# A vision tower on eight cores: query and key spreading as one masked VectorE product, two-batch norm statistics, and new instruction orders

### Which function is being tuned?

```python
h = gelu(patches(x) @ tok_weight + tok_bias)        # 82 tokens x 64 per image; patch 64 x 25, stride 12
h = h + relu_attn(layernorm(h))                     # one head of 64, causal, relu / row count instead of softmax
h = h + moe6(layernorm(h))                          # 6 experts of three layers, top 2, router with a hidden layer
h = h + rope_attn(layernorm(h))                     # causal softmax, rope on the last 16 of 64 dimensions
h = h + moe8(layernorm(h))                          # 8 experts of two layers, gelu, top 2
# layernorm: (x - mean) / sqrt(var + 1e-5), over the 64 features, without scale or shift
```

### What was edited?

`q0` and `k1` are no longer cleared by GpSimd and filled by ScalarE. VectorE writes each whole tile in one product: the bank, broadcast over the two image slots, times a mask `halves` of ones and zeros (for keys of the scale and zeros), which comes in with the early pack. ScalarE keeps the copy of the rope queries. A statistics instruction now reads two images with their features interleaved (even positions one image, odd ones the other), so its two halves are the means and squared deviations of two images, and the combining steps shrink to one. `warm_until` and the early `keep_warm` leave TensorE's list, short `keep_warm` calls appear later in it, GpSimd clears the blank tile first, and the orders of all engines are new.

```diff
+        "halves": np.kron(np.eye(2), np.ones((D, 1)))[:, [0, 1, 0, 1]].astype(np.float32) * np.array([1.0, 1.0, SCALE, SCALE], np.float32),
...
-PACK_EARLY = [("ra_raw", (4, D)), ("relu_mask", (L,))]
+PACK_EARLY = [("ra_raw", (4, D)), ("halves", (4,)), ("relu_mask", (L,))]
...
         h = per_quarter("h", [L, Q, D])
-        stats = [per_quarter(f"stats{i}_", [L, Q, 6]) for i in range(4)]
...
+
+        def batch_stats(i, c):
+
+            both_batches = stats[i][c][:].rearrange("p j (s k) -> p (j s) k", k=3)
+            return both_batches[:, :, 1], both_batches[:, :, 2]
 
         with nc.Block() as block:
...
                 def clear_tiles():
-                    for t in (*q0, *k1, *cp[0], *cp[1]):
+                    for t in (*cp[0], *cp[1]):
...
                         pool.wait_ge(powered, 1)
                     pool.wait_ge(spread_known[i], c + 1)
...
                 preps = [prepare(0), prepare(1)]
+                clear_blank()
                 clear_weights()
-                clear_blank()
                 clear_tiles()
                 root(0, 0)
                 root(0, 1)
+                root(1, 0)
+                go(preps[0], 6)
...
 
-                def copy_apart(dst, src):
-                    for s in (0, 1):
-                        rows = slice(s * D, (s + 1) * D)
-                        ins = act.activation(dst[rows, :, s, :], src[rows].rearrange("p (j l) -> p j l", l=L), ACT.Copy)
-                    return ins
-
-                def ra_copy_q(c):
-                    act.wait_ge(tiles_cleared, N_TILES)
-                    act.wait_ge(ra_q_done, c + 1)
-                    copy_apart(q0[c], ra_xqo[:, 0:QCOLS]).then_inc(ra_q_ready, 1)
...
 
-                def copy_qk(c):
-
+                def copy_q(c):
                     act.wait_ge(qk_done, c + 1)
-                    act.activation(q1[c][:], sa_front[:, 0:QCOLS], ACT.Copy)
-                    for s in (0, 1):
-                        rows = slice(s * D, (s + 1) * D)
-                        ins = act.activation(k1[c][rows, :, s, :], sa_front[rows, QCOLS:2 * QCOLS].rearrange("p (j l) -> p j l", l=L), ACT.Copy, scale=SCALE)
-                    ins.then_inc(qk_ready, 1)
+                    act.activation(q1[c][:], sa_front[:, 0:QCOLS], ACT.Copy).then_inc(q_copied, 1)
 
...
                 def sa_project_v(c):
-                    pe.wait_ge(qk_ready, c + 1)
+                    pe.wait_ge(q_copied, c + 1)
...
                     pe.wait_ge(rounded16, 2)
-                    pe.wait_ge(qk_ready, c + 1)
+                    pe.wait_ge(q_copied, c + 1)
...
                 warm_up()
-                taps(0, 0, 4)
-                keep_warm(8, 3)
-                taps(0, 4, 13)
+                taps(0, 0, 13)
                 taps(1, 0, 2)
                 multiply_first()
                 turn_patches(0)
-                taps(1, 2, 13)
-                taps(2, 0, 1)
+                taps(1, 2, 12)
                 multiply_second()
                 ra_turn(0)
+                taps(2, 0, 2)
+                taps(1, 12, 13)
+                taps(2, 2, 3)
+                ra_query(0)
+                ra_value(0)
                 turn_patches(1)
...
-                ra_score(1)
-                layer1(0, 0, 1, 3)
-                ra_mix(1)
-                warm_until(2, 20, 26)
+                layer1(0, 0, 0, 2)
                 ra_turn(2)
+                layer1(0, 0, 2, 3)
...
+                logits(1, 1)
+                layer1(1, 1, 0, 1)
                 sa_project_v(2)
-                sa_score(2)
-                logits(1, 1)
-                layer1(1, 1, 0, 2)
+                keep_warm(3, 1)
+                turn_p(2)
+                keep_warm(5, 1)
+                sa_mix(2)
                 sa_turn(3)
-                turn_p(2)
+                keep_warm(3, 1)
                 sa_project(3)
-                sa_mix(2)
+                layer1(1, 1, 1, 2)
                 turn_combine(1, 0)
                 place(3)
                 layer1(1, 1, 2, 3)
+                spread(1, 0, 0, 1)
+                turn_experts(3, 2)
...
+                sa_project_v(3)
+                logits(1, 2)
+                sum_bias(1, 0)
+                sum_pair(1, 0, 0)
+                keep_warm(1, 1)
+                turn_p(3)
                 layer1(1, 1, 3, 4)
-                sa_project_v(3)
-                spread(1, 0, 1, 3)
-                keep_warm(2, 4)
-                turn_experts(3, 2)
-                keep_warm(1, 4)
-                turn_p(3)
...
                     n = Chain(dve, ln_chain[i][c])
-                    st = stats[i][c]
-                    mean, rstd, var, d, q, w = (small_ln[i][c][:, t, :] for t in range(6))
-                    half = D // 2
+                    mean, m2 = batch_stats(i, c)
+                    rstd, var = (small_ln[i][c][:, t, :] for t in range(2))
 
                     dve.wait_ge(added[i - 1] if i else stored, c + 1)
-                    for b in range(Q):
-                        ins = dve.bn_stats(st[:, b, :], h[c][:, b, :])
+                    for j in range(QPAIR):
+                        ins = dve.bn_stats(stats[i][c][:, j, :], h[c][:, 2 * j:2 * j + 2, :].rearrange("p b d -> p d b"))
                     n.mark(ins)
                     yield
                     n.settle()
-                    dve.scalar_tensor_tensor(q, st[:, :, 2], EPS * D, st[:, :, 5], ALU.add, ALU.add)
-                    n.mark(dve.tensor_tensor(d, st[:, :, 1], st[:, :, 4], ALU.subtract))
-                    yield
-                    n.settle()
-                    dve.scalar_tensor_tensor(mean, d, -0.5, st[:, :, 1], ALU.mult, ALU.add)
-                    n.mark(dve.scalar_tensor_tensor(w, d, half * half / D / D, d, ALU.mult, ALU.mult))
-                    yield
-                    n.settle()
-                    dve.scalar_tensor_tensor(var, q, 1.0 / D, w, ALU.mult, ALU.add).then_inc(spread_known[i], 1)
+                    dve.tensor_scalar(var, m2, 1.0 / D, EPS, ALU.mult, ALU.add).then_inc(spread_known[i], 1)
                     yield
                     if i >= 2:
                         dve.wait_ge(x_turned[i - 2], c + 1)
...
                     dve.tensor_tensor(h[c][:], images(ra_xqo), h[c][:], ALU.add).then_inc(added[0], 1)
+
+                def spread_apart(dst, src, mask):
+
+                    return dve.tensor_tensor(dst[:], src.rearrange("p (j l) -> p j l", l=L).unsqueeze(2).broadcast_to([128, QPAIR, 2, L]),
+                                             mask.unsqueeze(1).unsqueeze(3).broadcast_to([128, QPAIR, 2, L]), ALU.mult)
+
+                def ra_spread_q(c):
+                    dve.wait_ge(ra_q_done, c + 1)
+                    spread_apart(q0[c], ra_xqo[:, 0:QCOLS], P["halves"][:, 0:2]).then_inc(ra_q_ready, 1)
+
+                def sa_spread_k(c):
+                    dve.wait_ge(q_copied, c + 1)
+                    spread_apart(k1[c], sa_front[:, QCOLS:2 * QCOLS], P["halves"][:, 2:4]).then_inc(k_spread, 1)
...
                 routes = [[route(c) for c in range(NQ)], [route_last(c) for c in range(NQ)]]
-                go(norm[0][0], 6)
+                go(norm[0][0], 4)
+                ra_spread_q(0)
                 go(norm[0][1], 2)
                 weigh_scores(0)
-                go(norm[0][1], 2)
                 ra_add(0)
-                go(norm[1][0], 3)
-                go(norm[0][1], 1)
                 go(norm[1][0], 2)
                 go(norm[0][1], 1)
                 go(norm[1][0], 1)
-                go(norm[0][2], 4)
-                go(routes[0][0], 2)
-                go(norm[0][2], 1)
+                go(norm[0][1], 1)
+                go(norm[1][0], 1)
+                go(norm[0][2], 2)
+                ra_spread_q(1)
+                weigh_scores(1)
+                go(norm[0][2], 2)
+                ra_add(1)
+                go(routes[0][0], 3)
+                go(norm[1][1], 1)
                 go(routes[0][0], 1)
+                go(norm[1][1], 1)
                 go(norm[0][3], 1)
...
                 weigh(1, 2, 1, 2)
-                go(routes[1][3], 4)
+                go(routes[1][3], 3)
+                residual(1, 1)
                 weigh(1, 2, 2, 4)
-                residual(1, 1)
-                weigh(1, 3, 0, 2)
+                weigh(1, 3, 0, 4)
                 residual(1, 2)
-                weigh(1, 3, 2, 4)
                 residual(1, 3)
 
...
```

More of the change, by code:

```diff
@@ L209, in build @@
         h = per_quarter("h", [L, Q, D])
-        stats = [per_quarter(f"stats{i}_", [L, Q, 6]) for i in range(4)]
+        stats = [per_quarter(f"stats{i}_", [L, QPAIR, 6]) for i in range(4)]
         small_ln = [per_quarter(f"ln{i}_", [L, 6, Q]) for i in range(4)]
@@ L443, in _ @@
                 root(1, 3)
+                go(preps[1], 1)
                 root(2, 1)
                 root(3, 0)
-                add_input(0)
                 root(2, 2)
                 root(3, 1)
+                go(preps[1], 2)
+                add_input(0)
```

(204 more changed lines are left out.)

247 lines of the change are left out of this document (92 added, 155 removed).

### What does the profiler show before the change?

How to read it: one execution, slowest core, us unless ns; L and a number is a source line. 1 busy time by engine, 2 the same in 40 slices (tenths; PEclk the granted TensorE clock), 3 DMA queues, 4 the chain that set the end, 5 groups by cost and what they waited for, 6 DMA issues and landing times.

```text
span 109.0 us, 3009 instructions; the slowest of 8 cores (106.1 to 109.0 us)
## 1 busy us (share of the span) xinstructions
PE 98.7 (91%) x1051; PEld 79.5 (73%) x1051; DVE 75.0 (69%) x424; ACT 58.8 (54%) x175; POOL 35.7 (33%) x77
## 2 busy tenths in 40 slices
PE   3939999999999999999999899999989999899940
PEld 3926789778986877676776667888977688697830
DVE  0000005137839999999999999798999989899810
ACT  5000013530169878557877748887989996553200
POOL 8980001206956097304203132404300943200000
PEclk9999999999999999999999999999999999999999
DMA  2989999996000000000000000000000000000010
GB/s 38 261 207 283 250 330 271 343 326 250 17 0 3 6 6 0 0 6 0 3 6 0 0 0 0 6 3 0 0 6 0 0 0 3 15 25 0 23 41 28
DMA packets 2223, 7.51 MB, mean 69 GB/s; under 512 B 216, under 2 KB 800, under 8 KB 2208
## 3 DMA queue, kind: packets, MB, share of 16 engines
q1 hardware_dynamic: 2208, 7.32, 22.6%
HBM read 6.99 MB, written 0.34 MB: 67 GB/s over the span
## 4 chain that ended last, share of the span: by engine, by line
PE 69%; DVE 13%; DMA 6%; ACT 4%; issue 3%; POOL 1%; DVEq 0%
PE bank L758 16%; DMA head<-head_dram 6%; PE bank L859 6%; PE bank L938 5%; PE bank L911 4%; PE bank L855 3%; PE bank L709 3%; PE bank L773 3%; PE bank L874 3%; PE bank L799 3%; PE bank L935 2%; PE bank L968 2%; PE bank L806 2%; PE bank L792 2%; ACT h L546 2%
## 5 line engine op out<-in xcount | busy, mean ns | idle before, releaser
L416 POOL TENSOR_TENSOR ln<-ln,power 82x4 f32<-82x4 f32 x16 | 17.4, 1089 | 55.1 <-DVE ln L1231 54.9
L1219 DVE BATCH_NORM_STATS2 stats<-h 82x6 f32<-82x64 f32 x64 | 9.6, 209 | 20.4 <-ACT h L496 20.2
L1391 DVE TENSOR_TENSOR h<-bank,h 128x328 f32<-128x328 f32 x28 | 13.4, 490 | 0.6 <-PE bank L911 0.5
L492 ACT ACTIVATE patches<-bank,first 128x164 f32<-128x164 f32 x4 | 1.6, 398 | 22.0 <-PE bank L758 21.9
L758 PE MATMUL bank<-image,head 128*64 128x164 f32 x156 | 12.3, 306 | 0.0
L859 PE MATMUL bank<-xt,moe_pack 128*128 128x164 f32 x64 | 11.9, 314 | 0.3 <-ACT h L548 0.3
L758 PEld LDWEIGHTS bank<-image,head 128*64 128x64 f32 x156 | 10.4, 136 | 0.9 <-issue 0.8
L859 PEld LDWEIGHTS bank<-xt,moe_pack 128*128 128x128 f32 x64 | 9.3, 191 | 0.5 <-ACT h L548 0.5
L548 ACT ACTIVATE h<-bank,moe_pack 128x328 f32<-128x328 f32 x16 | 8.3, 532 | 1.7 <-PE bank L859 1.7
L1239 DVE TENSOR_TENSOR xn<-xn,ln 82x256 f32<-82x256 f32 x16 | 7.3, 456 | 2.7 <-POOL ln L416 2.1
L938 PE MATMUL bank<-h,moe_pack 128*64 128x164 f32 x96 | 8.8, 314 | 0.0
(11 more groups left out here) (164 smaller groups left out, 225.7 us busy)
## 6 DMA issues: line engine op xcount, KB each, us to landing
image<-image_dram SPq DMA_DIRECT2D x6, 504.0 KB, 13.4
moe_pack<-moe_dram SPq DMA_DIRECT2D x1, 975.5 KB, 19.8
moe_pack<-moe_dram SPq DMA_DIRECT2D x1, 796.5 KB, 17.1
head<-head_dram SPq DMA_DIRECT2D x1, 728.0 KB, 7.0
head<-head_dram SPq DMA_DIRECT2D x1, 696.0 KB, 8.7
late<-late_dram SPq DMA_DIRECT2D x1, 370.0 KB, 18.0
out_dram<-result SPq DMA_DIRECT2D x4, 82.0 KB
early<-early_dram SPq DMA_DIRECT2D x1, 169.0 KB, 9.8
```

The lines of the kernel that those rows point to most:

```text
L416: pool.tensor_tensor(small_ln[i][c][:, 1, :], small_ln[i][c][:, 2, :], power[0:L, 0:1].broadcast_to([L, Q]), ALU.pow).then_inc(rooted[i], 1)
L1219: ins = dve.bn_stats(st[:, b, :], h[c][:, b, :])
L1391: dve.tensor_tensor(hidden[:], both_images(second_bank[n % 2]), hidden[:], ALU.mult).then_inc(hm_ready[i], 1)
```

### How fast was the old version?

| | |
|---|---|
| time, median of 3 | 109.77 us (109.58 to 110.87) |
| the profiled execution | 110.74 us, span of its slowest core (1) 109.0 us, other cores 106.1 to 107.9 us |
| TensorE products busy | 98.7 us (91%), 1051 instructions |
| VectorE busy | 75.0 us (69%), 424 instructions |
| ScalarE busy | 58.8 us (54%), 175 instructions |
| GpSimd busy | 35.7 us (33%), 77 instructions |
| chain that ended last | PE 69%, DVE 13%, DMA 6%, ACT 4%, issue 3%, POOL 1% |
| five small steps of a norm (L1223, L1224, L1227, L1228, L1231), x16 each | 2.7, 2.5, 2.6, 2.4, 2.6 us |
| ScalarE half-copies for `q0` (L506) and `k1` (L562), x8 each | 2.4 and 2.4 us |

### Faster or slower?

Run time went down by 0.74%.

| | time, median | ratio to before (95%) | span of the slowest core |
|---|---|---|---|
| before | 109.87 us (20 runs) | 1 | 109.0 us |
| after | 109.28 us (20 runs) | 0.9926 (0.9897 to 0.9955) | 107.7 us |

The change is worth 0.7%, by the ratio about 0.8 us, where 2.9 us were forecast.

What follows compares the result with a forecast made beforehand. The prediction took TensorE and, almost as hard, VectorE to bound the kernel from 34 to 98 us. It summed 0.8 (norm), 1.8 and 0.3 (filler) to 2.9 us, from 109.8 to 106.9 us, range 105.2 to 108.9.

Steps and rivals of the forecast that it cites:

- the shorter norm: All 16 norms: a path about 0.5 us shorter through each closes part of TensorE's 2.3 us of gaps, saving 0.8 us.
- dropped blank products: TensorE's list: blank products removed early save 1.8 us, and only three fewer, net, elsewhere save 0.3 us.
- both bound the middle: From 34 to 98 us the kernel is held by TensorE, busy 61.7 of 64 us, and almost as hard by VectorE, 60.1.
- VectorE's net work: VectorE's busy time over the kernel: norm steps and statistics shrink, masked products are added, net about 7 us less, to some 68.
- the five small groups: The five tiny statistics steps of each of 16 norms on VectorE: about 12.8 us, of which about 10.2 us go.
- The masked products were netted against the norm: VectorE's sum: eight products at 490 ns add 3.9 us, set against about 10.2 us saved on the norms' small steps.
- The filler: Blank products on TensorE: eight between early taps take 1.82 us, twelve at 35.84 us take 1.31; most of the latter are replaced.
- the chain that ended last: The slowest core before: eight blank products stand between two batches of taps for 1.82 us, with no data wait behind them.
- The rival named beside the forecast: Scores wait for products in VectorE's full queue, filler removed at 10 us becomes waiting: 109.3 us; within 2% got 0.33.

### Why was the prediction wrong: the size, and which part gains?

**The main cause.** The forecast of 2.9 us was 0.8 for the shorter norm and 2.1 for dropped blank products. The kernel got only 0.7% faster (ratio 0.9926) because its parts nearly cancel. The new norm statistics alone, in the old orders, make the kernel 2.3% faster: 106.89 us, ratio 0.9774. The masked products together with the new orders take part of that back even at their best, with the end of the list mended as told below: 108.08 us and 0.9853. Either of the two without the other takes back more: the products in orders close to the old ones gave 110.82 us and 1.0117, the new orders with ScalarE's half-copies in place of the products 109.04 us and 0.9959. And as written, the new orders put the third quarter's output directly ahead of the fourth's, and two outputs issued back to back lengthen the end behind the last addition from 3.8 to 5.3 us on every core. Putting the third addition back ahead of the last expert steps brought the change from 0.9926 to 0.9853; the opposite move alone in the old kernel cost 1.3% (1.0133).

In us, from the first weighting of scores to the end of the span on core 0 (84.5 before): norm -2.4, products and new orders together +1.5, late third result +1.1, together +0.2 (84.8). The +1.5 can be taken two ways, since each was measured without the other: products in the old orders +3.5 and then the new orders -2.0, or the new orders +2.5 and then the products -1.0. So neither has a price of its own. The time nevertheless fell by 0.8 us, so about 1 us must come from ahead of that point. The three kernels with the new start of the order were each 0.6 to 1.0 us faster than this stretch says; for the three with the old start and a ratio it agrees with the time within 0.3 us. In the profiled executions, one of each kernel, the last of the eight cores reached its first weighting at 21.6 to 22.9 us with the new start and at 22.8 to 24.7 us with the old one. What at the start does it (the dropped filler, the blank tile cleared first, the order of taps) was not separated, but the old kernel without its fillers had its latest core at 24.7 us, so the dropped filler alone shows no such gain.

**That TensorE and VectorE both bound the middle** was right: between 34 and 98 us either is busy more than 59 of 64 us, before and after, and shortening the norm on VectorE moved the time.

**The gain of the shorter norm, forecast at 0.8 us,** measured 2.4 us. Its direction was right and the term was mis-sized: it was taken as part of TensorE's 2.3 us of visible gaps. The gaps on core 0 fell by only 1.1 us with the new norm alone, and yet 2.4 us were gained. TensorE's modelled busy time from the first weighting to the last addition shrank as well, from 77.9 to 76.7 us for the same 853 products. So this busy time holds something that shorter inputs take away, perhaps waiting, and gaps are not an upper bound of what they can give. Whether the 2.4 us come from the shorter path through each norm, as forecast, or from a VectorE list that is less full was not separated.

**VectorE's net work, forecast at 7 us less,** measured 4.1 us less (75.0 to 70.9). The durations were right (282 ns for the long statistics where 250 to 300 were estimated, 492 ns for the product where 490 were). The wrong step was to add up the busy time of the five small groups, 12.8 us: those instructions overlapped each other (0.15 us each, started as little as 0.07 us apart), and the norm alone took only 6.5 us off where the groups sum to 12. The Trainium skill (VectorE: DVE Perf Modes, the section on the TRN2 errata) says that a VectorE instruction whose source is in SBUF, the on-chip memory of these tiles, pays a fixed extra latency, whatever its size. The trace agrees that a large part is fixed: a step on 4 elements takes 162 ns, statistics on 64 elements 209 ns and on 128 elements 282 ns, so doubling the length costs a third more.

**The masked products were netted against the norm as work of the same engine, 3.9 us against 10.2, and the new orders were given no price but a gain.** This step failed: together they cost 1.5 us beside the norm alone (83.7 against 82.2 us). What a product costs depends on its place: a score on TensorE now waits for VectorE's list to arrive at the product. In the old orders TensorE waited 1.7 us for the queries in three places and 0.6 us for the keys, where with the norm alone it had not waited for them, out of 3.5 us that this kernel lost. The Trainium skill (PSUM — Partial Sum Buffer, Engine vs sequencer instructions) calls the queues of ScalarE, VectorE and GpSimd strictly first in, first out. The trace agrees for VectorE: in that kernel it stood 3.2 us in front of the first product, until 18.70 us, and the statistics behind it, whose input was written at 17.7 us, started only at 19.12 us. That particular wait cost nothing in the stretch compared, as it lies ahead of it, and the changed kernel has it too (2.95 us). The waits of TensorE are gone in the new orders: on all eight cores after the change it waits in no row for a masked product, and in these orders taking the products out again made the kernel slower, ratio 0.9959 against 0.9853, and 84.7 against 83.7 us from the first weighting to the end. So the price of 3.4% belongs to the products in orders not laid out for them, with one simple placement tried; other placements were not.

**The filler, forecast to give back 1.8 us early and 0.3 us late,** gave nothing that the stretches show. With both early groups of blank products, eight and twelve, removed from the old kernel, the stretch stayed at 84.7 against 84.5 us, and the fastest of four executions took 108.49 us. Twelve blank products of 1.31 us became, among others, one wait of 0.9 us for VectorE's attention addition, because TensorE's next step needed it. The forecast had read from the chain that ended last that no wait follows the filler. That shows only that the input of the next product was there when the filler ended, not that it would have been there without it. At the start the filler's length turned into waiting for data as well: between 5 and 21 us TensorE waits 0.6 to 2.4 us for images and the head on the eight cores before, 1.0 to 3.0 us in the old kernel without the fillers, and 2.3 to 3.5 us after the change. (The head is the first part of the data to be loaded.)

**The end was left out of the forecast.** The new order of the last lines was in the diff: the third quarter's addition had moved behind the last expert step. The range (105.2 to 108.9 us) would have held the kernel with that move undone, 108.1 us, and not the one measured, 109.28 us. That late place costs 1.1 us. The rival named beside the forecast (scores wait for the products in a full VectorE queue, and the early filler turns into waiting for the second half of the head, so that the time ends at 109.3 us) came true in time by luck: its first half was seen only in the old orders, its second half was seen, and it held neither the norm's larger gain nor the end.

### What carries over to other kernels?

Before netting work between engines, ask whose list each instruction stands in and who waits for the list to arrive there: here cutting a norm's steps in place gave 2.3% with no order touched, and moving a copy to another engine's full list cost 3.4% in orders close to the old ones. Time a change of operations and a change of orders apart; this kernel was better with the norm's part of the change alone (0.9774) than with all of it (0.9926), even with the end mended (0.9853). When an order is rewritten, read its last lines first: let the last but one output leave well ahead of the last, here 2.5 us, about the time that its data take to move.

### What did the runs show of the hardware?

Two 82 KB outputs issued back to back (0.6 us between their additions) end 5.2 to 5.3 us behind the last addition, and with about 2.5 us between them 3.7 to 3.8 us, on every core of every kernel here. Their data move no faster when both are under way: on core 3 after the change both moved at 37 GB/s between 102.6 and 107.2 us, and with the third result early the last one alone at 34 GB/s between 102.4 and 104.9 us of core 0. So the second of a close pair stands in line behind the first: 4.6 us of moving for both, less the 0.6 us between them, is 4.0 us against 2.5 us, which is the 1.5 us. Whether a queue or the memory sets that pace was not separated. The DMA engines are busy only a tenth of the time, 11% at 32 GB/s in the last 5.3 us of core 3, so it is not their mean load:

```profile
101.83:102.41 0.58, 0.12 (x2) 0.00 (x0) 0.43 (x2) 0.00 (x0) 0.00 (x0) 1.00 0.00 0
102.41:107.70 5.29, 0.00 (x0) 0.00 (x0) 0.00 (x0) 0.00 (x0) 0.00 (x0) 0.75 0.11 32
```

And the eight cores run one program with the same stretches: from the first weighting to the last addition the cores before agree within 0.1 us, while their starts differ by up to 2.8 us. TensorE waits for images or the head by then on each of them, 0.6 to 2.4 us between 5 and 21 us; the landing of these data is the likely source, not shown apart.
